# One stage for the norm after cross-attention and the slots' attention, and the first expert's weights loaded in it

## The edit

The stages `nb_` and `c_` become one, `norm_and_slots` (`f_`), written out step by step, without a loop in the program. In step s TensorE projects unit s and transposes unit s - 2; a batch entry's scores come 3 steps after its last unit began, its probabilities' transposes one step later and its mix one more. The normed rows and their transposes stay in SBUF for that (two buffers of a batch entry) and are stored to HBM as whole batch entries for the last stage. The folding of the weights stands in steps 2 and 3. There is one PSUM bank for the units' transposes (before: two), one for the probabilities' (before: two), two for the projection (before: four), and x is held six units deep (before: eight), cT four. `w1` and `wg` of the first expert and the experts' biases are loaded during the joint stage, into SBUF that both stages share; `hT` is written straight into the experts' tile. `project_norm` itself is still used for `na_`.

```diff
-def slot_attention(nc, dr, sem):
+def norm_and_slots(nc, dr, sem, first):
...
+        R, CT, CH = 6, 4, 2 * K4
+        SCORES, TURNS, MIX = T4 + 3, T4 + 4, T4 + 5
+        STEPS = UNITS + MIX - T4 + 1
+        SETUP = 2
...
+        def at(s, lag):
+
+            return (s - lag) // T4 if (s - lag) % T4 == 0 and 0 <= s - lag < UNITS else None
...
         @block.sync
...
+            for u in range(CT, UNITS):
+                load(u)
+                if u == 2 * T4:
+                    for tile, n in ((wv[:, :, :], "d_wv"), (wo[:, :, :], "d_wo"), (slots[:, :], "slots"),
+                                    (bo[:, :], "d_bo"), (gamma[:, :], "e_g"), (beta[:, :], "e_b")):
+                        sp.dma_start(tile, dr[n]).then_inc(sem["f_end_in"], 16)
+                if u == UNITS // 2:
+                    sp.dma_start(first["w1"][:, :, :], dr["w1"](0)).then_inc(sem["d_w1_in0"], 16)
+                if u == UNITS // 2 + 3:
+                    sp.dma_start(first["wg"][:, :, :], dr["wg"](0)).then_inc(sem["d_wg_in0"], 16)
+                if u == UNITS // 2 + 6:
+                    sp.dma_start(first["bias"][:, :, :, :], dr["e_bias"]).then_inc(sem["d_const_in"], 16)
+                if u % T4 == 2 and u >= 2 * T4:
+                    store((u - 2 * T4) // T4)
...
         @block.tensor
...
+            def turn_probs(b, i):
+                pe.wait_ge(sem["f_probs"], 2 * b + i + 1)
+                if b or i:
+                    pe.wait_ge(sem["f_pt"], 2 * b + i)
+                for r in range(T4):
+                    mm = pe.transpose(ps_t[:, r * P:(r + 1) * P], sc[b % 2][:, i, r * P:(r + 1) * P], ident[:, :])
+                mm.then_inc(sem["f_probs_turned"], 1)
...
+            for s in range(STEPS):
+                if s < UNITS:
+                    project(s)
+                if s == SETUP:
+                    queries()
+                if s == SETUP + 1:
+                    folded()
+                if at(s, TURNS) is not None:
+                    turn_probs(at(s, TURNS), 0)
+                if 0 <= s - 2 < UNITS:
+                    turn(s - 2)
+                if at(s, TURNS) is not None:
+                    turn_probs(at(s, TURNS), 1)
+                if at(s, SCORES) is not None:
+                    scores(at(s, SCORES))
+                if at(s, MIX) is not None:
+                    mix(at(s, MIX))
...
         @block.vector
...
+            for s in range(STEPS):
+                if 0 <= s - 3 < UNITS:
+                    turned_out(s - 3)
+                if s < UNITS:
+                    add(s)
+                    stats(s)
+                if s == SETUP:
+                    spread()
+                if s == SETUP + 1:
+                    folded_out()
+                if 0 <= s - 1 < UNITS:
+                    scales(s - 1)
+                if at(s, SCORES) is not None:
+                    soft(at(s, SCORES))
+                if at(s, MIX) is not None:
+                    mixed_out(at(s, MIX))
...
+            dve.tensor_copy(first["hT"][:, :, 0:SB], ps_t[:, :].rearrange("p (k n) -> p k n", k=K4))
...
         @block.scalar
...
+            for s in range(STEPS):
+                if s < UNITS:
+                    std(s)
+                if 0 <= s - 1 < UNITS:
+                    norm(s - 1)
+                if at(s, SCORES) is not None:
+                    softexp(at(s, SCORES))
+                if at(s, TURNS) is not None:
+                    pt_out(at(s, TURNS))
...
-def experts(nc, dr, sem):
+def experts(nc, dr, sem, first):
...
-        w1 = [sb(f"w1{i}", [P, K4, F]) for i in range(2)]
-        wg = [sb(f"wg{i}", [P, K4, F]) for i in range(2)]
+        w1 = [first["w1"], sb("w11", [P, K4, F])]
+        wg = [first["wg"], sb("wg1", [P, K4, F])]
...
-            sp.dma_start(hT[:, :, 0:SB], dr["hT"]).then_inc(sem["d_const_in"], 16)
-            sp.dma_start(bias[:, :, :, :], dr["e_bias"]).then_inc(sem["d_const_in"], 16)
-            sp.dma_start(ident[:, :], dr["ident"]).then_inc(sem["d_const_in"], 16)
...
-    run(project_norm, norm_sems("nb_"), "nb_", 2 * K4, False)
-    run(slot_attention, C_SEMS)
-    run(experts, D_SEMS)
+        run(norm_and_slots, F_SEMS, first)
+        run(experts, D_SEMS, first, last=FIRST_SEMS)
```

More of the change, by code:

```diff
@@ L1038, in early @@
     return isinstance(s, int) and s < n
-def slot_attention(nc, dr, sem):
+def norm_and_slots(nc, dr, sem, first):
     with ExitStack() as ctx:
         def sb(name, shape, dt=F32):
-            return ctx.enter_context(nc.sbuf_tensor("c_" + name, shape, dt))
+            return ctx.enter_context(nc.sbuf_tensor("f_" + name, shape, dt))
         def ps(name, shape):
-            return ctx.enter_context(nc.psum_tensor("c_" + name, shape, F32))
-        wq, wkT, wv, wo = (sb(n, [P, K4, E]) for n in ("wq", "wkT", "wv", "wo"))
+            return ctx.enter_context(nc.psum_tensor("f_" + name, shape, F32))
+        R, CT, CH = 6, 4, 2 * K4
+        SCORES, TURNS, MIX = T4 + 3, T4 + 4, T4 + 5
+        STEPS = UNITS + MIX - T4 + 1
+        SETUP = 2
+        w = sb("w", [P, CH, E])
+        cT = [sb(f"cT{i}", [P, CH, P]) for i in range(CT)]
+        x = [sb(f"x{i}", [P, E]) for i in range(R)]
+        y = [sb(f"y{i}", [P, T4, E]) for i in range(2)]
+        yT = [sb(f"yT{i}", [P, K4, S]) for i in range(2)]
+        bias = sb("bias", [P, E])
+        mixed = sb("mixed", [P, B, K4, HS])
+        wv, wo = (sb(n, [P, K4, E]) for n in ("wv", "wo"))
+        slots, bo, gamma, beta = (sb(n, [P, E]) for n in ("slots", "bo", "gamma", "beta"))
+        a = sb("a", [P, K4, HS])
+        sc = [sb(f"sc{i}", [P, 2, S]) for i in range(2)]
+        pt = sb("pt", [P, T4, HS])
+        qd = sb("qd", [P, K4, HQ, NS])
+        ident = first["ident"]
@@ L1092, in _ @@
[L1092 to L1097, removed]
@@ new lines, in _ @@
+            sp.dma_start(w[:, K4:CH, :], dr["nb_wo"][:, K4:CH, :]).then_inc(sem["f_const_in"], 16)
+            sp.dma_start(bias[:, :], dr["nb_bo"]).then_inc(sem["f_bias_in"], 16)
+            sp.dma_start(ident[:, :], dr["ident"]).then_inc(sem["f_const_in"], 16)
+            for u in range(1, CT):
+                load(u)
+            for tile, n in ((wq, "d_wq"), (sqT[:, :, :], "sqT"), (cols[:, :, :], "d_cols"), (wkT, "d_wkT")):
+                sp.dma_start(tile, dr[n]).then_inc(sem["f_setup_in"], 16)
@@ L1104, in _, with project @@
+            for b in range(B - 2, B):
+                store(b)
+            sp.wait_ge(sem["f_o"], 2)
+            settle()
+            sp.dma_start(dr["o1"], o[:, :]).then_inc(sem["f_out"], 16)
+            sp.wait_ge(sem["f_out"], 16)
+            for i in range(2):
+                sp.wait_ge(sem[f"f_stored{i}"], 16 * B)
         @block.tensor
         def _(pe):
[L1106 to L1110, removed]
+            def project(u):
+                pe.wait_ge(sem[f"f_in{u % R}"], 32 * (u // R) + 32)
+                if u >= 2:
+                    pe.wait_ge(sem["f_summed"], u - 1)
+                for k in range(CH):
+                    mm = pe.matmul(ps_o[u % 2][:, :], cT[u % CT][:, k, :], w[:, k, :], start=(k == 0), stop=(k == CH - 1))
+                mm.then_inc(sem["f_projected"], 1)
@@ L1111, in scores, with turn, queries @@
+            def turn(u):
+                pe.wait_ge(sem["f_y"], u + 1)
+                if u:
+                    pe.wait_ge(sem["f_yT"], u)
+                for k in range(K4):
+                    mm = pe.transpose(ps_y[:, k * P:(k + 1) * P], y[u // T4 % 2][:, u % T4, k * P:(k + 1) * P], ident[:, :])
+                mm.then_inc(sem["f_turned"], 1)
+            def queries():
+                pe.wait_ge(sem["f_setup_in"], 64)
+                for m in range(K4):
                     for k in range(K4):
-                        mm = pe.matmul(ps_s[:, t, :], a[:, k, t * P:(t + 1) * P], xT[j][:, k, :],
+                        mm = pe.matmul(ps_m[:, 0, m * NS:(m + 1) * NS], wq[:, k, m * P:(m + 1) * P], sqT[:, k, :],
@@ L1125, in mix, with folded @@
[L1125 to L1129, removed]
+                mm.then_inc(sem["f_q_ready"], 1)
+            def folded():
+                pe.wait_ge(sem["f_qd"], 1 + K4 * HQ)
+                for m in range(K4):
+                    mm = pe.matmul(ps_m[64 * (m % 2):64 * (m % 2) + 64, 1, m // 2:m // 2 + 1],
+                                   qd[:, m, :, :].rearrange("p h s -> p (h s)"), cols[:, 1, m:m + 1],
+                                   start=True, stop=True)
+                mm.then_inc(sem["f_cb_ready"], 1)
+                for k in range(K4):
+                    for m in range(K4):
+                        mm = pe.matmul(ps_s[:, k // 2, (k % 2) * HS + m * 64:(k % 2) * HS + (m + 1) * 64],
+                                       wkT[:, m, k * P:(k + 1) * P], qd[:, m, :, :].rearrange("p h s -> p (h s)"),
+                                       start=True, stop=True)
+                mm.then_inc(sem["f_a_ready"], 1)
@@ new lines, in scores @@
+            def scores(b):
+                pe.wait_ge(sem["f_yT"], T4 * b + T4)
```

(181 more changed lines are left out.)

187 lines of the change are left out of this document (84 added, 103 removed).

## What the kernel has to compute

```python
x = _layernorm(x + _L0_xattn_ref(x, ctx, ctx, ...), axis=-1)      # ends with out @ Wo + bo
# in the slot FFN, NS = 16 slots per batch entry, 16 heads of 32, F = 2048:
q = jnp.broadcast_to(slot_query, (Bx, NS, D))
o = q + _mha(q, x, x, d_Wq, d_bq, d_Wk, d_bk, d_Wv, d_bv, d_Wo, d_bo)
h = _layernorm(o.reshape(Bx, E, S, D), e_ln_g, e_ln_b)
u = silu(einsum('besd,edf->besf', h, e_W1) + e_b1)
g = silu(einsum('besd,edf->besf', h, e_Wg) + e_bg)
y = einsum('besf,efd->besd', u * g, e_W2) + e_b2
out = _mha(x, o + y, o + y, c_Wq, ...)
```

## The kernel as it stood

| | |
|---|---|
| time, median of 3 runs | 4386.11 us (4383.04 to 4398.4) |
| the profiled execution's own time, its span | 4376.34 us, 4374.3 us |
| TensorE matmuls, busy | 3696.4 us (85%) |
| VectorE, ScalarE, GpSimd busy | 2237.7, 1664.4, 1860.9 us (51%, 38%, 43%) |
| mean granted TensorE clock | 0.933 of full |
| HBM read, written | 762.63 MB, 403.44 MB |

### One profiled run, no edit

The page is one execution under the profiler, slowest core; times in us unless marked ns, Lnnn a source line. Parts: engine busy times, 40 slices in busy tenths (PEclk is TensorE's granted clock), DMA queues, the critical chain, the costliest instruction groups (busy, mean ns, idle before and its releaser), DMA issues. The chain is left out here.

```text
span 4374.3 us, 68169 instructions
## 1 busy us (share of the span) xinstructions
PE 3696.4 (85%) x19584; PEld 2301.6 (53%) x19584; DVE 2237.7 (51%) x6130; ACT 1664.4 (38%) x3627; POOL 1860.9 (43%) x1684
## 2 busy tenths in 40 slices
PE   5888888888888886769999999999797766887686
PEld 4666666767666663335555556555343441211144
DVE  4766677666676765845555555555332221111155
ACT  4666666666666662323333333333111100000023
POOL 3766676767666774424444444444210000000012
PEclk9999999999999998989999999999898888988798
DMA  6999999999999995555555555555456119999723
GB/s 256 401 378 381 372 390 375 390 374 399 379 381 382 375 398 182 180 186 176 176 176 176 177 177 177 177 176 173 128 180 194 58 63 405 408 412 408 302 78 115
DMA packets 566768, 1169.16 MB, mean 267 GB/s; under 512 B 35312, under 2 KB 225136, under 8 KB 517360
## 3 DMA queue, kind: packets, MB, share of 16 engines
q1 hardware_dynamic: 561968, 1158.57, 71.8%
q10 hardware_dynamic: 4032, 7.34, 0.4%
q0 software_dynamic: 512, 0.26, 0.0%
HBM read 762.63 MB, written 403.44 MB: 267 GB/s over the span
## 5 line engine op out<-in xcount | busy, mean ns | idle before, releaser
L433 POOL TENSOR_SCALAR a_sc<-a_sc,a_inv 128x512 f32<-128x512 f32 x512 | 818.4, 1602 | 378.8 <-DVE a_inv L383 294.3
L1004 POOL TENSOR_SCALAR b_sc<-b_sc,b_inv 128x128 f32<-128x128 f32 (+3 forms) x512 | 550.8, 1085 | 658.1 <-DVE b_inv L957 658.1
L284 ACT ACTIVATE a_stage_q<-a_ps_q 128x640 f32<-128x640 f32 x512 | 360.4, 704 | 462.8 <-PE a_ps_q L201 437.8
L962 DVE COPY b_pt<-b_ps_t 128x128 f32<-128x128 f32 (+3 forms) x512 | 250.0, 488 | 547.3 <-PE b_ps_t L863 547.3
L390 DVE COPY a_pt<-a_ps_t 128x512 f32<-128x512 f32 x512 | 353.5, 691 | 273.9 <-PE a_ps_t L187 236.6
L376 DVE CUSTOM_DVE_ANT_0 a_sc<-a_ps_s,a_rq 128x512 f32<-128x512 f32 x512 | 353.7, 691 | 198.5 <-PE a_ps_s L177 146.2
L918 ACT ACTIVATE b_sc<-b_sc,b_mx 128x128 f32<-128x128 f32 (+3 forms) x512 | 281.0, 550 | 446.5 <-DVE b_mx L951 446.5
L274 ACT ACTIVATE a_sc<-a_sc,a_mx 128x512 f32<-128x512 f32 x512 | 370.0, 723 | 78.5 <-DVE a_mx L376 77.0
L175 PE MATMUL a_ps_s<-a_ks,a_qs 128*128 128x512 f32 x512 | 260.5, 509 | 141.4 <-DMA a_rk<-band_k 106.5
L284 ACT ACTIVATE a_stage_k<-a_ps_k 128x640 f32<-128x640 f32 x512 | 358.8, 701 | 31.1 <-DMA band_k<-a_stage_k 31.1
L187 PEld LDWEIGHTS a_ps_t<-a_ident,a_sc 128*128 128x128 f32 x2048 | 249.3, 144 | 217.2 <-issue 198.8
(11 more groups left out here) (200 smaller groups left out, 6161.3 us busy)
## 6 DMA issues: line engine op xcount, KB each, us to landing
band_q<-a_stage_q SPq DMA_DIRECT2D x128, 1280.0 KB, 9.4
band_k<-a_stage_k SPq DMA_DIRECT2D x128, 1280.0 KB, 12.0
a_rk<-band_k SPq DMA_DIRECT2D x128, 1024.0 KB, 13.9
a_rq<-band_q SPq DMA_DIRECT2D x256, 512.0 KB, 14.6
d_w<-in_e_W SPq DMA_DIRECT2D x32, 4096.0 KB, 38.7
b_xT<-x1T SPq DMA_DIRECT2D x64, 1024.0 KB, 5.7
b_cT<-in_ctxT SPq DMA_DIRECT2D x64, 1024.0 KB, 8.3
d_wg<-in_e_Wg SPq DMA_DIRECT2D x16, 4096.0 KB, 28.9
```

What stands on the lines that cost most here:

```text
L284: act.activation(st[h % 2][:, t, :].rearrange("p (a n) -> p a n", a=2), src[:, :, 0:WIN // 2], ACT.Copy).then_inc(sem[f"a_{kind}_staged"], 1)
L433: pool.tensor_scalar(sc[n][:, :], sc[n][:, :], inv[:, n:n + 1], None, ALU.mult)\
L1004: pool.tensor_scalar(sc[i][:, 0:width(i)], sc[i][:, 0:width(i)], inv[:, i:i + 1], None, ALU.mult).then_inc(sem["b_normed"], 1)
```

## A guess before measuring

TensorE bounds the norm stage, latencies the slots' stage. Terms of 437 us plus 32 of new waits and about 15 for draining make 484 in place of 566, 82 less: 4304 us, range 4270 to 4340, 8 times in 10.

## Measured

The edit saved 2.6% of the run time.

The kernel with the change takes 4275.37 us (median of 4 runs, 4274.03 to 4279.47), beside 4392.02 us for the kernel before in the same comparison (4383.04 to 4398.4): a ratio of 0.9737, 95% interval 0.9715 to 0.976. That is 117 us less; the two profiled spans differ by 102.2 us.

What follows compares the result with a forecast made beforehand.

Steps and rivals of the forecast that it cites:

- Puts the slots' matmuls between projections and removes those waits: Slots' stage and first expert: removes idle TensorE during loads and folding, 7.5 us per entry for rows, 19.68 us for weights.
- an entry's scores: Joint stage, each batch entry: scores priced at 7.03 us as in the norm stage, in place of 8.81.
- 4 us of new wait per entry: Joint stage: TensorE idles for the one PSUM bank ScalarE empties behind the next square root and norm; 32 us in all.
- 15 for draining: End of the joint stage: draining the last entry, where no projection hides the softmax, costs about 15 us.
- the forecast's sum: Norm stage's start to the second expert's first matmul: 484 us in place of 566, including new waits and draining.
- the first loads: Start of the joint stage: the first loads take about 17 us.
- the slots' tail: End of the slots' work: about 20 us, as before the change.
- the barrier with the first expert: After the slots' tail: a barrier of 4 us, then the first expert without its waits, about 33 us.
- The experts' later pace: Experts' stage: pace set by weights and a serial chain per expert, shifting as a whole and keeping the 82 us gain.
- The strongest way to the other side: Joint stage: in-order queues add 6 us of wait in each of 32 steps, 192 us, giving about 4464; slower overall 0.03.

## Looking back

### Why the prediction was right, and by how much it was short

The forecast was 4304 us, 82 us faster, and the kernel takes 4275.37 us, in the stated range of 4270 to 4340 but close to its lower end.

**The main cause.** TensorE no longer waits for loads that were asked for too late. In the kernel before it waited 7.4 to 7.7 us for x in each of six batch entries (45.3 us), 25.6 us for the slots' constants, and 19.7 and 4.5 us for the first expert's two wide weights, 95 us in all. Each of these was taken out in runs of its own. Rows of the slots' stage asked for four entries ahead, with the stages kept apart, took 59 us off the time (4324.79 us beside 4384.16); the constants loaded early as well, 76 us (4308.22 beside 4384.14); and the first expert's weights early with its rows handed over in SBUF, and the tiles placed as after, 40 us without any joint stage (4344.52 beside 4384.16). With the weights loaded late again the joint kernel took 4294.33 us, 19 more.

**"Puts the slots' matmuls between projections and removes those waits."** The waits went, but the placing between projections is not what removed them. From the end of cross-attention to the transposes of h, the kernel before needs 505.4 us, the joint stage 432.4, and two separate stages with early loads 428.2. What the overlap saved at the change of stages (folding's first matmuls in 3.64 us against 6.98 after idle time, and no 7.11 us of wait between the stages) it gave back in its own waits, and in slower matmuls behind them: six waits of 2.63 us, and seven of 0.5 to 2.2 us, 9.2 together, when the last two entries drain. With ScalarE's copies moved ahead of the next unit's square root and norm the joint stage needs 412.2 us, 16 less than the separate stages as they were run. So the overlap can gain, but not as the change has it.

**The clock.** The forecast priced an entry's scores at 7.03 us once its wait is gone, in place of 8.81, and that held. In the kernel before, the six entries behind a wait of 7.4 to 7.7 us had scores of 8.5 to 8.8 us, at a granted clock of 0.86 of full on average. In the separate stage with rows asked for early TensorE was busy throughout, the clock was 1.00 and the scores took 7.03 us. In the joint stage, with its waits of 2.63 us, it was 0.98 over six entries, and their scores took 7.03 us too.

**The step that was mis-sized: 4 us of new wait per entry, 32 in all, and 15 for draining.** The forecast said that the second half of an entry's probabilities waits for the one PSUM bank that ScalarE empties, behind the next unit's square root and norm and a table load. The wait was found there, but was 2.63 us, and six times, 15.8 us; the last two entries have no next unit. ScalarE's timeline of the kernel after, from the end of one entry's exp, shows why it is shorter:

```profile
3197.89 0.19 ACT L1408 ACTIVATION_READ_ACCUMULATOR f_sc<-f_sc,f_sm 128x1 f32 x1
3198.09 1.28 ACT L1393 ACT_TABLE_LOAD   x1
3204.40 0.29 ACT L1393 ACTIVATE f_st<-f_st,f_eps 128x1 f32<-128x1 f32 x1 [5.02 <-DVE f_st L1288]
3204.64 0.81 ACT L1401 ACTIVATE f_y<-f_x,f_st 128x512 f32<-128x512 f32 x1
3205.36 0.58 ACT L1416 ACTIVATE f_pt<-f_ps_t 128x512 f32<-128x512 f32 x1
```

The table is loaded at once, 5 us ahead of the square root that waits for VectorE's statistics. The forecast had put its 1.28 us on the chain, and they are not on it. What holds the copy (the last row) back is the wait for the statistics, the square root and the norm, and with the copies moved ahead of these the wait was 0.34 us. The Trainium skill, "ScalarE: Activation LUTs", section "What ACT_TABLE_LOAD costs", gives about 1283 ns for the load; the trace agrees with 1.28 us. It adds 1380 ns of drain to each switch, and no such time shows here: the exp's accumulator was read out by 3198.08 and the load began at 3198.09. In the run with the copies moved first, the copy ended at 3208.29, the load ran from 3208.31 to 3209.59, and the square root began at 3209.60.

From the end of cross-attention to the second expert the forecast's sum was 484 us, and the trace has 466.3: 16 of the 17.7 us between them are these entries' waits, and all other terms together missed by under 2 us. That is in part luck, for misses of 1.5 to 4.4 us cancel: three projections behind the waits took 4.4 us longer, which no term held, while the first loads took 15.5 us (17 in the sum), the slots' tail 17.9 (20), and the barrier with the first expert 34.0 (37). The 15 us for draining came out, but not as idle time alone: 9.2 us were waits, and about 6 us slower matmuls between them, such as the two mixes at 8.63 and 8.89 us in place of 7.07.

**"The experts' later pace ... shifts as a whole and keeps that gain."** It kept the gain, but the pace itself changed, from 30.7 to 30.0 us per expert, 10.6 us over 15 experts. The kernel before with only the experts' SBUF tiles allocated in the order of the kernel after took 4370.59 us beside 4384.14 (ratio 0.9949 to 0.9979), 449.0 us for those experts against 459.9, with 421 GB/s in place of 410. Why that order is faster stays open. That the stage is paced by its weights shows in another pair: in the run with rows four entries ahead the last matmuls of an expert took 15.3 us on average and not 16.7, and the experts still came every 30.7 us. The Trainium skill, "HBM Reference", section "Specifications (TRN2)", says that a core streaming alone reaches about 425 GB/s and is bounded by its DMA engines; 421 GB/s with the engines full agrees.

**The strongest way to the other side**, 6 us of new wait in every unit's step by in-order queues, did not come about: once the units run, steps without an entry's probabilities show no idle time between the matmuls.

The sum closes: 17.7 us of the stretch to the second expert and 10.6 us of pace, taken from 4304, make 4275.7. That it closes so well is partly chance: the stages ahead of the change vary by 12 us between profiles, and the forecast was taken from 4386 us, where the kernel before took 4392 in the comparison.

### What to carry to other kernels

Before two stages are merged to hide waits, ask for each wait's load earlier within the stages as they are: deeper buffers for the rows, and the constants loaded during the stage before, gave here as much as the merge (428.2 us for that stretch against 432.4). In a merged stage, order each engine's instructions so that what frees a single buffer stands ahead of work that waits for something else; one such move was worth 20 us of 432. And when tiles move in SBUF, measure a stage that is bound by DMA again, though nothing in it was changed.

### What the runs showed that was not expected

- The order in which the experts' tiles lie in SBUF changed the rate of the same 4 MB loads from 410 to 421 GB/s. The last 15 experts took 448.6 to 449.3 us in all five kernels with the new order, and 459.7 to 460.2 us in the three with the old one. The cause is not known.
- Three of six projections right after the 2.63 us wait took 8.2 to 8.7 us, at a granted clock of 0.81 to 0.86, and three took 7.03. With a wait of 0.34 us all took 7.03 us.
- The stages ahead of the change, the same in all kernels here, made the end of cross-attention vary by 12 us between profiles, which is a tenth of the gain that was to be explained. Self-attention alone ended between 1686.9 and 1699.8 us.
